# Two-expert layers: the results' way back spread over three engines and two issuers

**Profiler page.** How to read it: one execution, slowest core, us unless ns; L and a number is a source line. 1 busy time by engine, 2 the same in 40 slices (tenths; PEclk the granted TensorE clock), 3 DMA queues, 4 the chain that set the end, 5 groups by cost and what they waited for, 6 DMA issues and landing times. The chain is left out here.

```text
span 1414.2 us, 21991 instructions
## 1 busy us (share of the span) xinstructions
PE 1119.9 (79%) x6014; PEld 761.2 (54%) x6015; DVE 734.8 (52%) x2363; ACT 684.1 (48%) x1978; POOL 482.8 (34%) x622
## 2 busy tenths in 40 slices
PE   5648992699999999339983687839999999996784
PEld 2526771455555554327762555625666666664563
DVE  5682226546666653662226773255555555565622
ACT  4323441357777775114432433326666766661431
POOL 0007762111111111027750046623333333333573
PEclk9668996559999999559995869959999999996897
DMA  4401113000000000401112021120000000002113
GB/s 135 157 1 47 50 43 110 0 1 1 1 0 0 0 1 0 157 15 49 48 46 61 33 102 39 47 97 1 1 2 1 1 1 1 1 1 105 45 51 84
DMA packets 42375, 54.40 MB, mean 38 GB/s; under 512 B 7072, under 2 KB 36224, under 8 KB 41136
## 3 DMA queue, kind: packets, MB, share of 16 engines
q1 hardware_dynamic: 34096, 36.54, 7.7%
q0 software_dynamic: 8192, 16.79, 4.6%
HBM read 39.65 MB, written 13.66 MB: 38 GB/s over the span
## 5 line engine op out<-in xcount | busy, mean ns | idle before, releaser
L914 DVE TENSOR_TENSOR moe_hidden<-bank,moe_silu 128x352 f32<-128x352 f32 (+1 forms) x128 | 62.4, 487 | 251.4 <-ACT moe_silu L780 251.4
L1646 POOL TENSOR_SCALAR rel_prob<-rel_prob,rel_rz 128x256 f32<-128x256 f32 x256 | 119.2, 478 | 208.0 <-DVE rel_rz L1792 207.9
L715 PE MATMUL bank<-moe_wu,moe_xgT 128*128 x512 | 176.0, 468 | 1.0 <-DVE moe_hidden L914 0.9
L615 POOL DMA_INDIRECT moe_xg<-moe_tokens,moe_source x128 | 125.5, 981 | 150.1 <-DVE moe_source L897 112.3
L1753 ACT ACTIVATE rel_prob<-rel_prob,rel_nmax 128x256 f32<-128x256 f32 x256 | 127.1, 499 | 86.3 <-DVE rel_nmax L1785 86.3
L621 POOL DMA_INDIRECT moe_results<-moe_y,moe_target x128 | 125.7, 982 | 73.3 <-DVE moe_y L920 55.6
L1296 PE MATMUL bank<-foc_prob,foc_v 128*32 128x256 f32 x512 | 138.0, 397 | 1.7 <-ACT foc_prob L1369 1.7
L1450 DVE TENSOR_REDUCE foc_nmax<-bank 128x2 f32<-128x512 f32 x128 | 88.5, 691 | 92.7 <-PE bank L1265 88.2
L248 PE MATMUL bank<-identity,stream_n 128*128 128x128 f32 x128 | 34.5, 430 | 127.5 <-DVE stream_n L207 73.8
L1376 ACT ACTIVATE foc_junk<-bank,foc_nmax 128x256 f32<-128x256 f32 x256 | 118.3, 470 | 34.3 <-DVE foc_nmax L1450 33.8
L1785 DVE CUSTOM_DVE_ANT_0 rel_prob<-bank,rel_bias 128x256 f32<-128x256 f32 x256 | 93.3, 421 | 57.3 <-PE bank L1697 57.3
(11 more groups left out here) (304 smaller groups left out, 2295.1 us busy)
## 6 DMA issues: line engine op xcount, KB each, us to landing
moe_back<-moe_results SPq DMA_DIRECT2D x24, 256.0 KB, 4.2
moe_wu<-in_ffn_up SPq DMA_DIRECT2D x2, 2816.0 KB, 10.2
moe_wu<-in_ffn_up SPq DMA_DIRECT2D x2, 2048.0 KB, 8.3
rel_flip<-rel_table SPq DMA_DIRECT2D x1, 3072.0 KB, 10.3
moe_wd<-in_ffn_down SPq DMA_DIRECT2D x2, 1536.0 KB, 14.5
moe_tokens<-stream_n SPq DMA_DIRECT2D x8, 256.0 KB, 8.4
moe_xg<-moe_tokens,moe_source POOLq DMA_INDIRECT x128, 2.6
moe_results<-moe_y,moe_target POOLq DMA_INDIRECT x128, 2.3
```

The costliest lines, as they stand in the source:

```text
L615: pool.indirect_dma_start(xg[k % UNROLL][:, :], None, tokens.ap(), bass.IndirectOffsetOnAxis(ap=source[:, k:k + 1], axis=0)).then_inc(gath ...
L715: ins = pe.matmul(c.bank[2 * half + t % 2][:, 0:F], xgT[t % 2][:, :], w, start=True, stop=True)
L1646: ins = pool.tensor_scalar(part, part, rz[:, k % PRING, j, t:t + 1], 1.0, ALU.mult, ALU.mult)
```

**Old kernel.**

| what | before |
|---|---|
| time, median of 3 runs | 1412.77 us (1410.18 to 1425.5) |
| the profiled execution: time, and span of its core | 1416.0 us, 1414.2 us |
| TensorE busy | 1119.9 us, 79% of the span |
| VectorE busy | 734.8 us, 52% |
| ScalarE busy | 684.1 us, 48% |
| GpSimd busy | 482.8 us, 34% |
| mean granted TensorE clock | 0.87 of full speed |
| loads of the results (all four expert layers) | 24 of 256 KB, median 4.2 us from issue to landing |

**Computes.**

```python
    def _L0_ffn_ref(hidden_states, wqkv, w1, w2):
        ...
        top_logits, idx = jax.lax.top_k(logits, TOP_K)
        scores = jax.nn.softmax(top_logits.astype(jnp.float32), axis=-1).astype(hidden_states.dtype)
        ...
        for e in range(E):
            h1 = x_rep @ w1[e].T
            a, g = jnp.split(h1, 2, axis=-1)
            he = jax.nn.silu(a) * g @ w2[e].T
            out = out + jnp.where((expert_ids == e)[:, None], he, jnp.zeros((), out.dtype))
        out = out * scores.reshape(-1, 1)
        combined = out.reshape(N, TOP_K, h).sum(axis=1)
        return combined.reshape(b, s, h)
    ...
    x = x + _L0_ffn_ref(_layernorm(x, axis=-1), L0_ffn_wqkv, L0_ffn_w1, L0_ffn_w2)
    x = x + _L0_attn_b_ref(_layernorm(x, axis=-1), ...)
    x = x + _L0_ffn_ref(_layernorm(x, axis=-1), L0_ffn_wqkv, L0_ffn_w1, L0_ffn_w2)
    x = x + _L1_attn_a_ref(_layernorm(x, axis=-1), ...)
```

**Change tried.** In the two-expert layers the loads of the second choice are issued by ScalarE, those of the first still by SyncE. Of each chunk, GpSimd weights two of the four first-choice tiles in place, ScalarE all four second-choice tiles in place. VectorE weights and adds the other two first-choice tiles as before, then adds GpSimd's two tiles with one operation of 256 columns, and ScalarE's four with one of 512 columns.

```diff
@@ -548,6 +548,8 @@
+        results_ready = c.sem(tag + "results_ready")
+        back_by_act, back_by_pool = c.sem(tag + "back_by_act"), c.sem(tag + "back_by_pool")
@@ -585,10 +587,10 @@
             rv = results.ap()[0:SPARE, :].rearrange("(k t p) d -> p k t d", p=P, k=top_k)
+            sp.sem_inc(results_ready, 1)
             for i in range(CHUNKS):
-                for k in range(top_k):
-                    t0 = k * TILES + i * TPC
-                    sp.dma_start(back[:, t0:t0 + TPC, :], rv[:, k, i * TPC:(i + 1) * TPC, :]).then_inc(back_loaded[i], 16)
+                cut = slice(i * TPC, (i + 1) * TPC)
+                sp.dma_start(back[:, cut, :], rv[:, 0, cut, :]).then_inc(back_loaded[i], 16)
@@ -627,6 +629,12 @@
+            if not top1:
+                for i in range(CHUNKS):
+                    pool.wait_ge(back_loaded[i], 32)
+                    for t in range(i * TPC, i * TPC + 2):
+                        ins = pool.tensor_scalar(back[:, t, :], back[:, t, :], t1[2][:, t:t + 1], 1.0, ALU.mult, ALU.mult)
+                    ins.then_inc(back_by_pool, 1)
@@ -792,6 +800,18 @@
             pipeline(act, step)
+            if not top1:
+                act.wait_ge(results_ready, 1)
+                rv = results.ap()[SPARE // 2:SPARE, :].rearrange("(t p) d -> p t d", p=P)
+                for i in range(CHUNKS):
+                    cut = slice(i * TPC, (i + 1) * TPC)
+                    act.dma_start(back[:, TILES + i * TPC:TILES + (i + 1) * TPC, :], rv[:, cut, :]).then_inc(back_loaded[i], 16)
+                for i in range(CHUNKS):
+                    act.wait_ge(back_loaded[i], 32)
+                    for t in range(i * TPC, (i + 1) * TPC):
+                        ins = act.activation(back[:, TILES + t, :], back[:, TILES + t, :], ACT.Copy,
+                                             scale=t1[3][:, t:t + 1])
+                    ins.then_inc(back_by_act, 1)
@@ -928,11 +948,16 @@
                 else:
-                    for k in range(top_k):
-                        for t in range(i * TPC, (i + 1) * TPC):
-                            ins = dve.scalar_tensor_tensor(c.x[:, t, :], back[:, k * TILES + t, :], t1[2 + k][:, t:t + 1],
-                                                           c.x[:, t, :], ALU.mult, ALU.add)
-                        link(ins)
+                    t0, end = i * TPC + 2, (i + 1) * TPC
+                    for t in range(t0, end):
+                        ins = dve.scalar_tensor_tensor(c.x[:, t, :], back[:, t, :], t1[2][:, t:t + 1], c.x[:, t, :],
+                                                       ALU.mult, ALU.add)
+                    dve.wait_ge(back_by_pool, i + 1)
+                    part = c.x[:, i * TPC:t0, :]
+                    link(dve.tensor_tensor(part, part, back[:, i * TPC:t0, :], ALU.add))
+                    dve.wait_ge(back_by_act, i + 1)
+                    part = c.x[:, i * TPC:end, :]
+                    link(dve.tensor_tensor(part, part, back[:, TILES + i * TPC:TILES + end, :], ALU.add))
```

**Effect.** The kernel now needs 0.73% more time.

| what | before | changed |
|---|---|---|
| time, median of 20 runs each | 1424.91 us | 1432.91 us |
| ratio of the times, 95% interval | | 1.0073 [1.0039, 1.0107] |
| the profiled execution: span | 1414.2 us | 1419.5 us |
| VectorE busy | 734.8 us | 728.8 us |
| ScalarE busy | 684.1 us | 694.3 us |

The kernel became slower by 0.7%, about 10 us (the medians are of all runs, the ratio leaves disturbed ones out). The work moved as intended: VectorE lost 6 us, ScalarE and GpSimd gained 10 and 8.

The account below looks back on a forecast made before the run. VectorE bounds the two-expert layers' ends; its four chunks fall from 9.8 to 7.6 us, making the loads the bound. That saves 2.1 us a layer, about 4.2 us for both (0.3%): 1408.5 us, range 1402 to 1415 us.

Parts of the forecast that it names:

- The sign: Whole kernel: faster, 1408.5 us; chances 0.04 faster by over 1%, 0.93 within 1%, 0.03 slower by over 1%.
- Nothing runs at the end of the layer but the way back, and VectorE sets its end: End of both two-expert layers: every microsecond is on the path; VectorE ends at 235.05 us, its last 4 us alone.
- VectorE's work on a chunk falls from 2.8 to about 1.9 us: Way back, per chunk: 8 x 0.35 = 2.8 us becomes 1.75 us, or about 1.9 us with two hand-overs.
- GpSimd's two tiles take 2 x 0.53 us, ScalarE's four 4 x 0.28 us, the addition of 256 columns 0.37 us: Way back, per chunk: GpSimd's and ScalarE's times hide beside each other; VectorE waits some 0.4 us for them.
- The loads become the bound, and 2.1 us are gained in each layer: Two-expert layer's end: last chunk lands near 230.6 us, work ends near 232.9 us in place of 235.05.
- Issuing from two engines can bring the first chunk some 0.4 us earlier: Start of the way back's loads: first chunk some 0.4 us earlier, but hardly the last.
- Slower only if GpSimd and VectorE hinder each other and the clock falls: Strongest opposite case: slowing eats the gain, low TensorE clock for some 15 us more of matmuls; about 1418 us.

**Why the prediction was wrong.**

It forecast 1408.5 us, within a range of 1402 to 1415 us, about 4 us below the 1412.77 us of before that it knew. The kernel took 1432.91 us, outside that range, and became slower by 0.73% [0.39, 1.07]. A part of the distance is the level: over 20 runs the kernel before took 1424.91 us. The sign was wrong all the same. The change stayed within 1%, to which the prediction gave 0.93, but that covers both signs and says nothing for its mechanism.

**The main cause.** In a two-expert layer GpSimd issues 80 gathers and scatters, and its drain at the layer's exit then takes 6.6 us behind its last work. Before, this drain started right behind the last scatter and was hidden beneath the loads and VectorE's additions. The change put GpSimd's weighting between the scatter and the drain, so the drain came after everything: the next layer started 6.3 us behind VectorE's last addition in place of 1.3 us, and the two layers' ends together took 7.0 us more. With one drain put right behind the last scatter, and all of the change kept, the exit's drain fell from 7.9 to 1.4 us, the next layer started 13.7 us behind the first load's issue in place of 18.2 us, and the kernel ran at 0.9928 [0.989, 0.9966] of before. With GpSimd's weighting left out it ran at 0.993 [0.9889, 0.997]. In these two kernels the ends themselves are 2.6 us shorter than before, and read at an equal mean clock they are 3 to 4 us faster. The rest of their gain of 10 us goes with a TensorE clock that rose earlier in the next layer (between 300 and 305 us in their traces, 315 and 320 us before), and whether the change brought that stays open.

Point by point:

- *Nothing runs at the end of the layer but the way back, and VectorE sets its end.* This is the step that failed. It is right for the work, and wrong for the layer: the path has one piece more behind VectorE, all engines' exit. The prediction ended its sum with VectorE's last addition and silently kept 1.3 us for the rest, where the exit took 6.3 us, as GpSimd's drain had moved behind its weighting. The profile of before showed it: a drain of GpSimd of 7.8 us in the view of the block's line, and GpSimd idle for 16.4 us at the next layer's start.
- *VectorE's work on a chunk falls from 2.8 to about 1.9 us.* Right. Its operations on the last two chunks of the first layer, from 230.97 to 234.80 us, took 3.83 us for both.
- *GpSimd's two tiles take 2 x 0.53 us, ScalarE's four 4 x 0.28 us, the addition of 256 columns 0.37 us.* Measured: 0.47 us for one on GpSimd (median), 1.28 us for ScalarE's four together, and 0.42 us for the addition. Too high by 0.1 us a chunk on GpSimd, too low by 0.2 us on ScalarE and by 0.05 us on VectorE, and none of it decides.
- *The loads become the bound, and 2.1 us are gained in each layer.* VectorE's end came 1.6 us sooner in the first layer (11.95 in place of 13.57 us behind the first load's issue) and 1.3 us sooner in the second. So the way back did become shorter, by a third less than forecast. The bound was only half right: by 232.13 us, 9.3 us behind the first issue, the last chunk was there (forecast 9.1 us), but VectorE was still on the chunk before it and took it up at 233.12 us without a wait. Its end came 2.7 us behind that landing, not 2.3 us.
- *Issuing from two engines can bring the first chunk some 0.4 us earlier.* It came later: VectorE's first weighting started 3.90 us behind the first load's issue in the first layer and 4.22 us in the second, against 3.77 and 3.84 us before.
- *Slower only if GpSimd and VectorE hinder each other and the clock falls.* The right engine for the wrong reason. Side by side, VectorE's weighting of a tile took 0.35 us in the median as before, and GpSimd's at most 0.80 us. In the profiled executions the clock rose no later than before (between 310 and 315 us, against 315 and 320 us), and the mean clock was 0.872 against 0.870.

The traces show what the drain waits for only so far. It takes its 6.6 us while no operation of GpSimd is recorded, and also when it starts 10.8 us behind the last scatter with all loads landed, as it did in a kernel in which GpSimd only waited for the loads. The Trainium skill, "PSUM — Partial Sum Buffer", section "Engine vs sequencer instructions", says that a drain waits for the engine to go fully idle. By that rule, the trace agrees that the drain outlasts the weighting ahead of it, but it goes on for 6.6 us more when no operation is recorded. The Trainium skill, "DMA: Bandwidth & Descriptors", section "SWDGE vs HWDGE vs iDMA", says that the descriptors of transfers issued from GpSimd are made by software on GpSimd itself. That fits a drain that is long only behind gathers and scatters; no run here looked inside it.

**What to carry to other kernels.**

An engine that is free early may be paying its exit in that free time. Before giving it late work, look at what its queue does behind its last instruction (drains, semaphores), and add that to the path. If it issues gathers or scatters, either leave it alone after the last of them, or drain it right there, while others still wait for the loads. Here the two came out alike, at 0.993 of before each, so GpSimd's share of the weighting was worth next to nothing: from the first load's issue to VectorE's end it was 24.8 us for both layers with VectorE doing that share, and 24.5 us with GpSimd's help.

**What the runs showed of the hardware.**

In this program the length of GpSimd's drain goes with the number of its gathers and scatters since the last drain, in the two counts that it has. These are, of the kernel before, the drain at the end of a one-expert layer (view of line 495) and the last scatter ahead of it (timeline):

```profile
L495 POOLq DRAIN  x3: 34/162/5188, 922.2 to 931.8; - x3
```

```profile
922.39 0.97 POOL L621 DMA_INDIRECT moe_results<-moe_y,moe_target  x1 [0.32 <-DVE moe_y L920]
```

From the scatter's end (923.36 us) to the drain's (922.2 + 5.19 = 927.4 us) it is 4.0 us for that layer's 24 gathers and 24 scatters. In the two-expert layer it is 6.65 us, from 219.95 to 226.6 us, for 40 and 40. Both are 0.083 to 0.084 us for one, and the drain of the kernel in which GpSimd only waits for the loads, 6.59 us, gives 0.082 us. Two counts can't tell the number from whatever else grows with the layer. Once paid, it isn't paid again: with a drain right behind the last scatter, the second drain of the same layer took 0.1 us behind its last operation. In the channel attention layer, where GpSimd issues no gathers or scatters, a late operation cost nothing: the gap stayed 0.89 us.

A second issuer shortened the issue but hardly the transfer: the eight loads were issued in 2.2 us in place of 5.6 us, the DMA engines of the first layer fell idle about 9.0 us behind the first issue in place of 9.5 us, and the first chunk came 0.1 to 0.4 us later. The last addition came 1.6 us sooner there, and VectorE's shorter work has the larger part in it.
